# Register loads and register moves of an unrolled edge loop put at other places of the turn

**Profile.** How to read it: one execution, slowest core, us unless ns; L and a number is a source line. 1 busy time by engine, 2 the same in 40 slices (tenths; PEclk the granted TensorE clock), 3 DMA queues, 4 the chain that set the end, 5 groups by cost and what they waited for, 6 DMA issues and landing times.

```text
span 3692.7 us, 87343 instructions
## 1 busy us (share of the span) xinstructions
PE 3203.3 (87%) x16526; PEld 2551.1 (69%) x16527; DVE 2689.9 (73%) x9187; ACT 2675.2 (72%) x8169; POOL 1920.6 (52%) x1908
## 2 busy tenths in 40 slices
PE   3999999999999999699999999999998324699993
PEld 2788888888888887377777777777775224456662
DVE  4488888888888887868888888888888697111113
ACT  1399999999999998749999999999996223121220
POOL 1266666666666664026777777777772115211110
PEclk9999999999999999799999999999999555799997
DMA  6345555555555553035666666666662543122116
GB/s 139 89 131 137 137 137 139 137 137 137 137 137 137 138 136 87 12 102 144 151 150 152 150 151 152 150 151 151 151 151 59 114 113 97 51 85 79 63 53 150
DMA packets 307758, 450.29 MB, mean 122 GB/s; under 512 B 54740, under 2 KB 245637, under 8 KB 307690
## 3 DMA queue, kind: packets, MB, share of 16 engines
q0 software_dynamic: 94336, 247.57, 26.5%
q1 hardware_dynamic: 213354, 201.97, 22.2%
HBM read 399.16 MB, written 49.87 MB: 122 GB/s over the span
## 4 chain that ended last, share of the span: by engine, by line
PE 18%; issue 13%; DVE 12%; ACT 4%; DVEq 4%; SPq 1%; DMA 1%; POOL 1%; ACTq 1%; POOLq 0%
PE ps L1033 6%; PE ps L1023 6%; PE ps L937 4%; DVE zs L1317 3%; PE ps L903 2%; ACT ST L754 1%; DVE zs L1300 1%; DVEq L1258 1%; ACT resc L747 1%; DVE nlog L1300 1%; DVE mk L1291 1%; ACT mpos L731 1%; POOL tok_buf L644 1%; DVE HD L1384 1%; DVE HD L1503 1%
## 5 line engine op out<-in xcount | busy, mean ns | idle before, releaser
L631 POOL DMA_INDIRECT xj<-xl_table,src_step x1760 | 1726.1, 981 | 966.2 <-issue 467.6
L937 PE MATMUL ps<-XR,ST 128*128 x3520 | 955.1, 394 | 64.2 <-ACT ST L754 43.3
L903 PE MATMUL ps<-xj,Es 128*125 128x258 f32 x3520 | 916.9, 382 | 6.8 <-ACT Es L724 2.1
L1300 DVE CUSTOM_DVE_ANT_0 zs<-zs,att_relu 128x256 f32<-128x256 f32 x1760 | 783.0, 482 | 9.3 <-ACT zs L718 4.0
L937 PEld LDWEIGHTS ps<-XR,ST 128*128 128x128 f32 x3520 | 600.1, 190 | 212.2 <-issue 164.6
L903 PEld LDWEIGHTS ps<-xj,Es 128*125 128x125 f32 x3520 | 620.7, 188 | 105.7 <-DVE HD L1275 24.7
L1317 DVE TENSOR_TENSOR zs<-xj,ps 128x514 f32<-128x514 f32 x880 | 602.2, 684 | 29.4 <-PE ps L937 23.4
L1275 DVE SCALAR_TENSOR_TENSOR HD<-HD,resc,ps 125x258 f32 x880 | 423.5, 481 | 255.7 <-PE ps L903 139.2
L718 ACT ACTIVATE zs<-zs 128x512 f32<-128x512 f32 x880 | 545.6, 620 | 19.7 <-issue 8.6
L731 ACT ACTIVATE mpos<-dst_b,node_off 125x256 f32<-125x256 f32 x880 | 438.7, 499 | 94.2 <-DVEq L1249 48.1
L1291 DVE CUSTOM_DVE_ANT_0 mk<-mpos,ps,old_min 125x256 f32<-125x256 f32 x880 | 420.2, 478 | 55.0 <-issue 28.3
(11 more groups left out here) (258 smaller groups left out, 3861.1 us busy)
## 6 DMA issues: line engine op xcount, KB each, us to landing
dst_b<-dst_rows SPq DMA_DIRECT2D x880, 128.0 KB
xj<-xl_table,src_step POOLq DMA_INDIRECT x1760
XR<-in_L_ffn_w SPq DMA_DIRECT2D x16, 1024.0 KB, 7.8
ST<-ea_rows SPq DMA_DIRECT2D x880, 2.0 KB
xl_table<-XL SPq DMA_DIRECT2D x10, 1128.8 KB
tok_buf<-mpos SPq DMA_DIRECT2D x1, 7869.0 KB
XR<-tok_buf SPq DMA_DIRECT2D x8, 903.0 KB
y_tok<-mpos SPq DMA_DIRECT2D x1, 6144.0 KB
```

Of the source, the lines that this page charges most:

```text
L631: g.indirect_dma_start(xj[:, s, u, :], None, xl_table[l], bass.IndirectOffsetOnAxis(src_step[:, u, k:k + 1], 0)).then_inc(s_xj[s], 16)
L903: mm = t.matmul(ps[0:PB, 6, 0:WT], Es[:, s, u, :], xj[:, r, u, :], start=u == 0, stop=u == G - 1)
L937: mm = t.matmul(ps[:, 2 * s + u, 0:W], ST[:, r, u * P:(u + 1) * P], XR[:, bass.ds(blocks[j], 1), :].rearrange("p o w -> p (o w)"), start=T ...
L1300: return v.tensor_tensor_reduce(zs[:, s, u, 0:D], zs[:, s, u, 0:D], att_relu[:, :], 1.0, zs[:, s, u, D:W], ALU.mult, ALU.add, nlog[:, r, u ...
```

**Starting point.**

- time, median of 3: 3693.98 us (3691.21 to 3694.12)
- profiled execution: time / span: 3694.52 us / 3692.7 us
- PE busy: 3203.3 us (87%)
- PEld busy: 2551.1 us (69%)
- DVE busy: 2689.9 us (73%)
- ACT busy: 2675.2 us (72%)
- POOL busy: 1920.6 us (52%)
- 150 to 1500 us (layer 0's edges): PE / DVE / ACT busy: 1308.18 / 1123.81 / 1254.53 us
- 1600 to 2650 us (layer 1): PE / DVE / ACT busy: 988.53 / 903.05 / 954.33 us

**Computes.**

```python
def _gatv2(x, src, dst, eattr, Wl, Wr, We, att, b, n):
    xl = x @ Wl
    xr = x @ Wr
    ee = eattr @ We
    xj = xl[src]
    h = jax.nn.leaky_relu(xj + xr[dst] + ee, SLOPE)
    logits = h @ att
    m = jax.ops.segment_max(logits, dst, n)
    ex = jnp.exp(logits - m[dst])
    denom = jax.ops.segment_sum(ex, dst, n)
    alpha = ex / denom[dst]
    out = jax.ops.segment_sum(xj * alpha[:, None], dst, n)
    return out + b
```

**Change tried.** On ACT, PE and DVE the load of the eight block numbers moves within the first step of the turn (j = 0): on ACT from its head to behind the Relu of zs, on PE from ahead of the XR product to behind the aggregation, on DVE from its head to behind the sum zs, which is the step's last operation. The five register moves that keep the last numbers of a turn in `old` go on DVE and ACT from the end of the turn's last step to the last step but one, on ACT in the middle of that step. The copies from `old` to `held` stay at the turn's head. No operation on data changes.

```diff
@@ ACT @@
                     if j == 0:
                         held = [act.snap(r, min_val=0, max_val=NB - 1) for r in old] if not (isinstance(k, int) and k == 0) else None
-                        if live(k, 0, STEPS):
-                            _, blocks = nc.values_load_multi_w_load_instructions(
-                                block_of[0:1, bass.ds(k, UN)], engines=ACT_ONLY, min_val=0, max_val=NB - 1,
-                                skip_runtime_bounds_check_because=IN_RANGE)
                     if live(k, 2, STEPS):
                         s = (j - 2) % 2
                         act.wait_ge(s_zs, base + k - 1)
                         a.activation(zs[:, s, :, 0:D], zs[:, s, :, 0:D], ACT.Relu).then_inc(s_relu, 1)
+                    if j == 0 and live(k, 0, STEPS):
+                        _, blocks = nc.values_load_multi_w_load_instructions(
+                            block_of[0:1, bass.ds(k, UN)], engines=ACT_ONLY, min_val=0, max_val=NB - 1,
+                            skip_runtime_bounds_check_because=IN_RANGE)
                     if live(k, 4, STEPS):
...
                         a.activation(Es[:, s, :, :], ps[:, 5, 0:G * PB].rearrange("p (g n) -> p g n", g=G), ACT.Copy).then_inc(s_e, 1)
+                    if j == UN - 2 and live(k, 0, STEPS):
+                        for i in range(LAG):
+                            act.reg_mov(old[i], blocks[UN - LAG + i])
...
-                    if j == UN - 1 and live(k, 0, STEPS):
-                        for i in range(LAG):
-                            act.reg_mov(old[i], blocks[UN - LAG + i])
@@ PE @@
                         mm.then_inc(s_agg, 1)
+                    if j == 0 and live(k, 0, STEPS):
+                        _, blocks = nc.values_load_multi_w_load_instructions(
+                            block_of[0:1, bass.ds(k, UN)], engines=PE_ONLY, min_val=0, max_val=NB - 1,
+                            skip_runtime_bounds_check_because=IN_RANGE)
                     if live(k, 2, STEPS):
...
                     if live(k, 0, STEPS):
-                        if j == 0:
-                            _, blocks = nc.values_load_multi_w_load_instructions(
-                                block_of[0:1, bass.ds(k, UN)], engines=PE_ONLY, min_val=0, max_val=NB - 1,
-                                skip_runtime_bounds_check_because=IN_RANGE)
@@ DVE @@
                         held = [dve.snap(r, min_val=0, max_val=NB - 1) for r in old] if not (isinstance(k, int) and k == 0) else None
-                        if live(k, 0, STEPS):
-                            _, blocks = nc.values_load_multi_w_load_instructions(
-                                block_of[0:1, bass.ds(k, UN)], engines=DVE_ONLY, min_val=0, max_val=NB - 1,
-                                skip_runtime_bounds_check_because=IN_RANGE)
...
                         v.tensor_tensor(zs[:, s, :, :], xj[:, r, :, 0:W], ps[:, 2 * s:2 * s + 2, 0:W], ALU.add).then_inc(s_zs, 1)
-                    if j == UN - 1 and live(k, 0, STEPS):
+                    if j == 0 and live(k, 0, STEPS):
+                        _, blocks = nc.values_load_multi_w_load_instructions(
+                            block_of[0:1, bass.ds(k, UN)], engines=DVE_ONLY, min_val=0, max_val=NB - 1,
+                            skip_runtime_bounds_check_because=IN_RANGE)
+                    if j == UN - 2 and live(k, 0, STEPS):
                         for i in range(LAG):
                             dve.reg_mov(old[i], blocks[UN - LAG + i])
```

**Estimate beforehand.** Bound: a ring of hand-overs with PE, DVE and ACT nearly full. Border losses, 54 x (0.86 + 1.34) = 119 us at most, two thirds won, 79 us, gave 3615 us, 8 times in 10 between 3578 and 3668.

**Outcome.** Run time went down by 2.8%.

The changed kernel takes 3590.43 us (median of 4, 3585.42 to 3597.4) against 3693.76 us; the ratio is 0.9723, 95% interval 0.9706 to 0.974. That is 103 us less.

A forecast was written before the change was run, and what follows sets the result against it.

The forecast's parts named there:

- DVE's load of eight block numbers: Ahead of L1275, the turn's first DVE operation: the load takes 0.599 us of a 0.74 us wait; behind L1317 it is covered.
- PE's load: On PE, the load of block numbers stands behind the four products of L903; no saving of its own given.
- The strongest way to the other side: Loads not hidden at new places: DVE's 0.6 us stays exposed, PE and ACT add some 0.3 per turn; about 3725; slower 0.05.
- The moves: Five register moves, on DVE and ACT, go one step earlier, where they should be covered as well; no size given.
- the share that is won: Two thirds of the at most 119 us lost at the borders of both layers, 79 us, was taken as the gain.
- the loss from one step at each border: Step over the turn's border against an ordinary one: 3.64 against 2.78 us in layer 0, 3.78 against 2.44 in layer 1.
- the loop's branch and the copies of the old numbers: At the turn's border: they stay there, one reason to take only two thirds of 119 us; no size of their own.
- a ring of hand-overs without slack: Edge loops: each step is a ring of hand-overs in which PE, DVE and ACT are all nearly full.

**Why the prediction was right.**

The changed kernel took 3590.4 us against 3693.8; 3615 with a range of 3578 to 3668 was predicted. The direction and the mechanism were right, the gain was 103 us where 79 were given.

- The main cause of the gain is that DVE's load of eight block numbers, 0.6 us, no longer stands ahead of the first operation of a turn (the eight steps of the unrolled loop). Moving that load alone in the old kernel brought 68 us (ratio 0.9816) of the 103. In the profile of the changed kernel DVE's idle time of 0.74 us at the border became 0.19, and the waits of ACT and PE for DVE's results went from 59.1 and 27.9 us to 1.4 and 2.1. The prediction named this step first.
- The load is covered, as was said, and not shortened: 0.598 us against 0.599 before, but in the row looked at it runs from 1004.8 to 1005.4 us while the sum beside it, begun at 1004.97, ends at 1005.65. The prediction gave no figure for how much of it had been uncovered. At the old place it ran beside the same sum too, and ended 0.25 us after it in layer 0, 0.60 us in layer 1; now it ends about 0.2 us before.
- PE's load is the other part. It was hidden only in part behind 0.41 us of transposes; with it alone put back the kernel took 3624.4 us, 34 more. The prediction gave it a place and no price of its own.
- The strongest way to the other side, that PE and ACT stall where their loads now stand, and the kernel gets slower (about 3725 us), didn't happen. PE's waits for the logits ahead of their transposes fell to 2.1 us in all, and ACT's idle time ahead of the copy of Es from 12.4 to 6.1 us. PE's weight load behind its load of numbers shows 0.20 us of idle time, but the product of that step comes only about 0.05 us late, since four products, 1.03 us together, stand ahead. ACT's load put back made 3598.6 us, not to be told for certain from the changed kernel.
- The moves were said to be covered at their new place. They are, and alone they are worth nothing: 3590.3 us with them put back. They count only ahead of an uncovered load: with DVE's load put back 3640.4 us were measured, with the moves as well 3656.4. On DVE they take 0.18 us, and the turn grew by 0.15.
- The mis-sized term is the share that is won. The prediction read the loss from one step at each border, 0.86 us in layer 0 and 1.34 in layer 1. It called the sum, 119 us, the most that could be won, and took two thirds of it, because the loop's branch and the copies of the old numbers stay and layer 1 was to make up for some of its loss. No row stood behind the two thirds. By whole turns the loss was 23.20 - 8 x 2.784 = 0.93 us in layer 0 and 21.06 - 8 x 2.45 = 1.46 in layer 1 (2.784 and 2.45 are ordinary steps), 129 us in all. So the steps behind the border did not make good for it: each layer lost about 0.1 us more in a turn than the one step showed. And branch and copies were cheap as soon as no uncovered load followed them: what is left is 0.05 us of a turn in layer 0 and 0.40 in layer 1. With the moves back at their old place a turn of layer 0 takes 22.27 us, which is eight ordinary steps, so there branch and copies cost nothing. Won were 54 x (0.88 + 1.06) = 105 us by this measure, four fifths of the loss.

What stays open is the 0.40 us that a turn of layer 1 still loses. It lies in three steps: the one into the turn's first update on DVE and the two behind it take 2.61, 2.59 and 2.54 us (medians) against 2.45. Neither the branch nor the copies were measured alone.

**What to carry to other kernels.**

A register load from memory is work of an engine's sequencer. Look at what the engine does while it runs: placed behind an operation that is longer than the load and that the sequencer hands over early, it cost nothing that these runs show; placed ahead of the first operation of a turn, in a ring of hand-overs without slack, it costs its uncovered part in every turn, and most on the engine whose next operation the others wait for (here 50 us for DVE's load put back, 34 for PE's, 8 or less for ACT's). Price such a loss by the length of a whole turn against its ordinary steps, not by the one step that shows the gap; and test small sequencer work together with the load behind it, since alone it can measure as nothing (the moves: 0 us alone, 16 us ahead of the uncovered load).

**What the runs showed of the hardware.**

- Loading eight numbers into registers takes 0.598 us on DVE, 0.591 on PE and 0.548 on ACT (medians of 110 in the changed kernel), and 0.599, 0.592 and 0.547 at the old places.
- The load on DVE began before the operation ahead of it in the program had begun (1004.8 against 1004.97 us), and that operation ran from 1004.97 to 1005.65 while the sequencer was in the load until 1005.4. So an engine works on what it was handed while its sequencer loads registers.
- The five register moves on DVE stand in the trace as one instruction, 0.151 us at the new place and 0.179 at the old (medians).
